# Last-edge count pieces interleaved with expert tiles, own scores ahead of the first scan, and expert outputs folded into differences

## The edit

The sign steps of each ScalarE count piece are cut into parts and put behind the ScalarE work of expert tiles 17 to 31, five tiles a piece; TensorE multiplies the VectorE pieces behind tiles 20, 24 and 29, the ScalarE pieces behind tiles 22, 27 and 32, and transposes the two bounds behind tile 31. The count is finished behind tile 32 and stored and loaded ahead of the expert stores from 31 on. VectorE places a third instead of a half of the slots ahead of its last count piece, and computes the nodes' own scores (`graph_start`) ahead of the first scan. The bias pass over `ye` becomes `fold_experts`: bias added to all four, expert 0 subtracted from the other three, the residual added to expert 0; `combine` then multiplies experts 1 to 3 alone by their gates and adds them to that.

```diff
+        TILES = [17, 5, 5, 5]
+        DVE_AT, ACT_AT, ENDS_AT = [20, 24, 29], [22, 27, 32], 31
...
-        def count_steps_act(act, i):
+        def count_steps_act(act, i, lo, hi):
...
-            if i >= 2:
+            if i >= 2 and lo == 0:
                 act.wait_ge(t_used, i - 1)
...
-            for d in range(THI):
+            for d in range(lo, hi):
                 m = act.activation(hl[:, d], codes, ACT.Sign, bias=iota[:, d:d + 1], scale=-1.0)
-            m.then_inc(t_ok, 1)
+            if hi == THI:
+                m.then_inc(t_ok, 1)
...
-        def add_bias(v, e):
-            v.tensor_tensor(ye[:, e], ye[:, e], mid(b2r[:, e, :], SLOTS), ALU.add)
+        def fold_experts(v):
+            for e in range(EXPERTS):
+                v.tensor_tensor(ye[:, e], ye[:, e], mid(b2r[:, e, :], SLOTS), ALU.add)
+            v.drain()
+            for e in range(1, EXPERTS):
+                v.tensor_tensor(ye[:, e], ye[:, e], ye[:, 0], ALU.subtract)
+            v.drain()
+            v.tensor_tensor(ye[:, 0], ye[:, 0], h0[:, :, :], ALU.add)
+            v.drain()
...
         def combine(v, i):
...
-            for e in range(OWN):
+            for e in range(1, OWN):
                 v.tensor_tensor(prod[:, e, at, :], ye[:, e, at, :], bc(gates[:, at, e], H), ALU.mult)
-            v.drain()
-            v.tensor_tensor(prod[:, 0, at, :], prod[:, 0, at, :], h0[:, at, :], ALU.add)
             v.drain()
             for e in range(1, EXPERTS):
                 if e == OWN:
                     v.wait_ge(fin_prod[i], 1)
-                m = v.tensor_tensor(prod[:, 0, at, :], prod[:, 0, at, :], prod[:, e, at, :], ALU.add)
+                m = v.tensor_tensor(prod[:, 0, at, :], (ye if e == 1 else prod)[:, 0, at, :], prod[:, e, at, :], ALU.add)
                 v.drain()
...
# SyncE
-            for k in range(9 * EXPERTS):
+            for k in range(ACT_AT[-1] - 1):
+                expert_store(sp, k)
+
+            sp.wait_ge(hsum_ok, 1)
+            sp.dma_start(last_tab[0:NODES].rearrange("(a b) -> a b", b=DLO), hsum[:, :]).then_inc(hsum_st, 16)
+            sp.wait_ge(hsum_st, 32)
+            sp.dma_start(lastc[:, :], last_tab.rearrange("(p s) -> p s", s=SLOTS)).then_inc(hsum_in, 16)
+            for k in range(ACT_AT[-1] - 1, 9 * EXPERTS):
                 expert_store(sp, k)
...
-            sp.wait_ge(hsum_ok, 1)
...
# ScalarE
-            for k in range(9 * EXPERTS + 1):
+            for k in range(TILES[0]):
                 expert_act(act, k)
             for i in range(len(ACT_PIECES)):
-                count_steps_act(act, i)
-            steps_to_counts_act(act)
+                n = TILES[i + 1]
+                for q in range(n):
+                    k += 1
+                    expert_act(act, k)
+                    count_steps_act(act, i, THI * q // n, THI * (q + 1) // n)
+            for k in range(sum(TILES), 9 * EXPERTS + 1):
+                expert_act(act, k)
+                if k == ACT_AT[-1]:
+                    steps_to_counts_act(act)
+
             act.wait_ge(a_req, 1)
+            act.activation(n4[:, 0:2], n4[:, 0:2], ACT.Exp).then_inc(a_done, 1)
+            act.wait_ge(a_req, 2)
             exp_edges(act, 0, LEAST_COLS)
...
# TensorE
             for k in range(9 * EXPERTS + 1):
                 expert_tile(pe, k)
-            for i in range(len(DVE_PIECES)):
-                count_side_pe(pe, i)
-                if i == 1:
+                if k in DVE_AT:
+                    count_side_pe(pe, DVE_AT.index(k))
+                if k in ACT_AT:
+                    count_steps_pe(pe, ACT_AT.index(k))
+                if k == ACT_AT[-1]:
+                    steps_to_counts_pe(pe)
+                if k == ENDS_AT:
                     pe.wait_ge(upper_ok, 1)
...
-                count_steps_pe(pe, i)
-            steps_to_counts_pe(pe)
...
# VectorE
             nodes_dst(v)
-            chunk_dst(v, 0, SLOTS // 2)
+            chunk_dst(v, 0, SLOTS // 3)
+            count_side_dve(v, 2)
+            chunk_dst(v, SLOTS // 3, SLOTS)
             upper_dve(v)
-            count_side_dve(v, 2)
-            chunk_dst(v, SLOTS // 2, SLOTS)
+            graph_start(v, 16, 1)
+            score_constants(v)
             v.wait_ge(first_in, 16 * LEAST_COLS)
             scan_scores(v, 0, LEAST_COLS)
-            scan_sums(v, 0, LEAST_COLS, 1)
-            graph_start(v, 16, 2)
-            score_constants(v)
+            scan_sums(v, 0, LEAST_COLS, 2)
             v.wait_ge(ye_in, 16 * EXPERTS)
-            for e in range(EXPERTS):
-                add_bias(v, e)
+            v.wait_ge(res_in, 16)
+            fold_experts(v)
```

More of the change, by code:

```diff
@@ L537, in count_side_dve @@
             v.drain().then_inc(h_ok, 1)
-        def count_steps_act(act, i):
-            if i == 0:
+        def count_steps_act(act, i, lo, hi):
+            if i == 0 and lo == 0:
                 act.wait_ge(codes_ok, 1)
@@ L1745, in _ @@
                 sp.dma_start(ye[:, e], ye_rows[:, e]).then_inc(ye_in, 16)
-            sp.wait_ge(hsum_ok, 1)
-            sp.dma_start(last_tab[0:NODES].rearrange("(a b) -> a b", b=DLO), hsum[:, :]).then_inc(hsum_st, 16)
-            sp.wait_ge(hsum_st, 32)
-            sp.dma_start(lastc[:, :], last_tab.rearrange("(p s) -> p s", s=SLOTS)).then_inc(hsum_in, 16)
             first_rows = first_tab.rearrange("(p l) f -> p l f", l=LEAST_COLS)
@@ L1832, in _ @@
             evacuate_T(act, LAYERS + 2)
-            for k in range(9 * EXPERTS + 1):
+            for k in range(TILES[0]):
                 expert_act(act, k)
             for i in range(len(ACT_PIECES)):
-                count_steps_act(act, i)
-            steps_to_counts_act(act)
+                n = TILES[i + 1]
[7 more added lines that the diff above has]
+                    steps_to_counts_act(act)
             act.wait_ge(a_req, 1)
+            act.activation(n4[:, 0:2], n4[:, 0:2], ACT.Exp).then_inc(a_done, 1)
+            act.wait_ge(a_req, 2)
             exp_edges(act, 0, LEAST_COLS)
-            act.wait_ge(a_req, 2)
-            act.activation(n4[:, 0:2], n4[:, 0:2], ACT.Exp).then_inc(a_done, 1)
             act.wait_ge(a_req, 3)
@@ L2085, in _ @@
             scan_sums(v, LEAST_COLS, CW, 3)
-            v.wait_ge(res_in, 16)
             v.wait_ge(upper_in_ok, upper_want)
```

## The computation

```
h = (x_flat @ W_gat).reshape(M, HEADS, NUM_EXPERTS)
src = jnp.concatenate([edge_index[0], loops])      # indices past the last node are clamped
dst = jnp.concatenate([edge_index[1], loops])
e = jax.nn.leaky_relu(a_src[src] + a_dst[dst], negative_slope=0.2)
e_max = jax.ops.segment_max(e, dst, num_segments=M)
ee = jnp.exp(e - e_max[dst])
denom = jax.ops.segment_sum(ee, dst, num_segments=M)
agg = jax.ops.segment_sum(h[src] * (ee / (denom[dst] + 1e-16))[:, :, None], dst, num_segments=M) + b_gat
scores = _layernorm(agg, ln_gamma, ln_beta).reshape(M, HEADS, NUM_EXPERTS).mean(1)
topk_s, topk_i = jax.lax.top_k(scores, TOP_K)
w = jax.nn.softmax(topk_s, axis=-1)
for ei in range(NUM_EXPERTS):
    g = jnp.where(topk_i == ei, w, 0.0).sum(-1)
    hh = jax.nn.gelu(x @ W1[ei] + b1[ei], approximate=False)
    out = out + g[..., None] * (hh @ W2[ei] + b2[ei])
h = h + out
```

## Baseline

| what | before |
|---|---|
| time, median of 3 (lowest to highest) | 617.16 us (616.95 to 618.75) |
| the profiled execution's own time / its span | 613.87 us / 611.9 us |
| PE / DVE / ACT / POOL busy | 58% / 81% / 40% / 59% |
| granted TensorE clock, mean | 0.645 |

### One profiled run, no edit

How to read it: one execution, slowest core, us unless ns; L and a number is a source line. 1 busy time by engine, 2 the same in 40 slices (tenths; PEclk the granted TensorE clock), 3 DMA queues, 4 the chain that set the end, 5 groups by cost and what they waited for, 6 DMA issues and landing times.

```text
span 611.9 us, 7984 instructions
## 1 busy us (share of the span) xinstructions
PE 353.2 (58%) x2188; PEld 269.7 (44%) x2188; DVE 494.5 (81%) x1577; ACT 247.3 (40%) x604; POOL 359.3 (59%) x551
## 2 busy tenths in 40 slices
PE   0668988755456656408789999999816640000000
PEld 0662358755455646408646555565716640000000
DVE  4997889699999999997778999900199998597886
ACT  0112011043585848457523222222699961001422
POOL 3070000699999999910047777777767777186710
PEclk9998555766859787858855555555658555555555
DMA  9500000020000000002053332333201119702110
GB/s 261 118 3 1 0 2 1 36 104 1 0 2 1 1 2 0 2 1 55 18 141 52 46 44 40 44 45 45 38 9 11 12 11 256 143 8 59 11 39 34
DMA packets 39146, 25.93 MB, mean 42 GB/s; under 512 B 33130, under 2 KB 37179, under 8 KB 37815
## 3 DMA queue, kind: packets, MB, share of 16 engines
q1 hardware_dynamic: 31047, 22.68, 13.6%
q0 software_dynamic: 6304, 2.43, 6.1%
q10 hardware_dynamic: 1744, 0.25, 0.3%
HBM read 13.99 MB, written 11.35 MB: 41 GB/s over the span
## 4 chain that ended last, share of the span: by engine, by line
PE 34%; DVE 33%; ACT 14%; DMA 6%; DVEq 5%; POOL 3%; issue 3%; SPq 0%; ACTq 0%; POOLq 0%
PE wide L637 11%; ACT spread_room L553 10%; PE wide L646 10%; DVE oh L1221 9%; PE wide L1940 4%; POOL key L995 3%; DMA last_tab<-hsum 3%; DVE xc L887 3%; DVE s L884 2%; DVE key L1070 2%; DVE u L897 2%; PE bank L751 2%; DVE s L891 1%; DVE key L1066 1%; ACT sq L709 1%
## 5 line engine op out<-in xcount | busy, mean ns | idle before, releaser
L912 POOL DMA_INDIRECT late<-node_tab,srci x164 | 157.5, 960 | 101.9 <-issue 101.9
L646 PEld LDWEIGHTS wide<-w,oh 128*128 128x128 f32 x264 | 58.8, 327 | 48.4 <-issue 46.0
L935 POOL TENSOR_SCALAR spread_room<-spread_room,key 128x128 f16<-128x128 f16 x160 | 77.6, 505 | 1.6 <-issue 1.6
L637 PE MATMUL wide<-uT,w 64*128 64x512 f32 (+1 forms) x72 | 67.4, 1067 | 1.2 <-DVEq L2059 1.2
L932 POOL TENSOR_SCALAR late<-spread_room,key 128x128 f16<-128x128 f16 x160 | 66.1, 433 | 2.0 <-issue 2.0
L646 PE MATMUL wide<-w,oh 128*128 128x64 f32 x264 | 65.5, 428 | 0.8 <-ACT oh L685 0.8
L718 PE MATMUL wide<-eye,u 128*128 128x128 f32 x112 | 24.2, 401 | 71.3 <-DVE u L897 63.7
L553 ACT ACTIVATE spread_room<-wlin,iota 128x160 bf16<-128x160 bf16 x198 | 63.2, 414 | 0.0
L1221 DVE SCALAR_TENSOR_TENSOR oh<-iota,late 128x128 f16<-128x128 f32 x160 | 58.3, 428 | 0.0
L718 PEld LDWEIGHTS wide<-eye,u 128*128 128x128 f32 x112 | 21.2, 213 | 73.4 <-DVE u L897 65.6
L685 ACT ACTIVATE oh<-wide,b1c 128x512 f32<-128x512 f32 (+1 forms) x36 | 23.3, 651 | 57.5 <-PE wide L637 57.5
(11 more groups left out here) (354 smaller groups left out, 942.9 us busy)
## 6 DMA issues: line engine op xcount, KB each, us to landing
spread_room<-ye_tab SPq DMA_DIRECT2D x4, 1056.0 KB, 11.8
ye_tab<-oh SPq DMA_DIRECT2D x64, 64.0 KB
late<-node_tab,srci POOLq DMA_INDIRECT x164, 3.0
spread_room<-in_x SPq DMA_DIRECT2D x4, 576.0 KB, 9.9
late<-in_edge_index SPq DMA_DIRECT2D x2, 1024.0 KB, 6.2
tab_save<-tabs SPq DMA_DIRECT2D x1, 2048.0 KB, 6.3
scan_tab<-late SPq DMA_DIRECT2D x1, 1536.0 KB, 6.6
h<-h_tab SPq DMA_DIRECT2D x1, 1056.0 KB
```

The source lines that it names most:

```text
L637: pe.matmul(wide[:, (k % 2) * 512:(k % 2) * 512 + n], w1[lo:lo + 64, e, :], rhs, start=True, stop=True).then_inc(hid_mm, 1)
L646: last = pe.matmul(wide[:, (2 + b) * 512 + H * r4:(2 + b) * 512 + H * r4 + H], hidT[:, b, P * r4:P * r4 + P], w2[:, e, :], start=True, sto ...
L912: pool.indirect_dma_start(gath[:, l, :], None, node_tab, bass.IndirectOffsetOnAxis(ap=srci[:, l:l + 1], axis=0)).then_inc(signal, 16)
L935: pool.tensor_scalar(hi_rows[:, j, :], hi_rows[:, j, :], khi[:, c + j:c + j + 1], 0.0, ALU.mult, ALU.add)
```

## Measured

Change in run time: -2.6%.

The changed kernel takes 601.38 us (median of 4, 600.67 to 602.39) against 617.52 us (median of 4, 616.95 to 618.75): ratio 0.9737, 95% interval 0.9716 to 0.9758, so 16.1 us less. The traces can therefore account for about 11.3 of the 16.1 us. The rest is spread between executions and no trace shows where it lies.

The account below looks back on a forecast made before the run. The prediction took GpSimd's source gathers, busy until 521.7 us, to cap the gain from moving the count among the tiles. It summed -11.7 - 4.6 + 1 to about -15 us, giving 602 us, range 594 to 611.

Parts of the forecast that it names:

- GpSimd free earlier: Upper end gathers: GpSimd is busy with source gathers until 521.7 us, so they can start at most 11.7 us earlier.
- shorter combines: Two closing combines on VectorE: each loses one multiplication and one addition, about 1.15 us each, -4.6 us.
- the fold: VectorE, mostly under the gathers: eight passes add 9 us of work, charged 1 us net, with up to 8.
- The main cause: Expert tiles: signs go into tiles 17 to 31, removing 63.2 us behind them and VectorE's 43.5 us of idling.
- The cap: After the first scan: not all gain reaches the end; GpSimd's source gathers until 521.7 us limit it to 11.7 us.
- The tiles: Expert tiles: ScalarE needs about 5.3 us a tile against TensorE's 3.9, so they end near 482 to 488, not 436.
- The way to slower: Expert tiles wait out their signs, half the count products do not hide; tiles end near 516, about 629 us; slower 0.05.

## Review

### Why the prediction was right

The forecast was 602 us, by a sum of -11.7 us (GpSimd free earlier), -4.6 us (shorter combines) and +1 us (the fold); 601.38 us was measured. The main cause was named rightly, but the terms of the sum were mis-sized and made up for one another: the two traces show 11.3 us of the 15.3 that the sum gives, and the rest of the measured 16.1 us lies in no trace. That the forecast came within 1 us is luck.

- **The main cause is the place of the count among the expert tiles.** With only that part of the change the kernel took 602.28 us against 617.04 (ratio 0.9751), where the full change has 0.9737. Before, ScalarE wrote 63.2 us of sign steps behind the last tile, and VectorE stood idle 43.5 us until its first count piece had been multiplied. With VectorE's pieces among the tiles and the signs alone put back behind them, the kernel took 624.48 us, slower than before: the signs then start 17 us later, behind tiles that wait for VectorE's pieces, and VectorE waits 42 us in its first scan for exponentials that stand behind them on ScalarE. Moved among the tiles, the signs fit beside TensorE's work, and the first scan ends at 500.8 us instead of 524.2.

- **The cap is GpSimd's chain of gathers, as predicted.** The first scan gained 23.4 us, the trace's end 11.3. VectorE now waits 15.68 us for the last source rows. With the own scores put back behind the first scan, the fold started 7.45 us later, this wait fell to 8.22 us, the second scan began at the same 535.20 us and the kernel took 601.50 us.

- **The step "the upper end gathers can start 11.7 us earlier" was mis-sized.** They started at 533.13 us instead of 533.36. The wait of 11.7 us ahead of them is gone, but the prediction took the end of the source gathers as fixed at 521.7, and they ended 11.1 us later: the fold, eight passes over the expert outputs, now stands beside them, and eight gathers took 19.6 us instead of 10. About half of that is the old bias pass, four of the eight, which delayed upper gathers before. What came in place of the 11.7 us lies further back: the upper gathers no longer run beside passes over the expert outputs, and the lower ones do not wait 3.26 us for the second scan's store, so that the last gather starts 8.3 us earlier and VectorE's closing part for slots 0 to 15 (the lower part) 8.9 us earlier (576.77 instead of 585.63).

- **The two combines were put at -4.6 us; the size was right, but not all of it counts.** From the start of the lower part to the end the trace has 23.8 us instead of 26.3, so -2.4. The upper part was 2.6 us shorter too, but the lower rows landed 0.88 us after it had ended, so that part of it became a wait; the rest lies within the 8.9 us by which the lower part starts earlier. So -8.9 and -2.4 make the 11.3 us between the two traces. The medians differ by 16.1; the other 4.8 us are the distance of the two profiled executions from their medians and are not explained.

- **The fold was put at +1 us net, up to 8; it is about even.** With the new order and the old bias pass and combine the kernel took 601.74 us, the same. There, four gathers are slow instead of eight, and the last gather starts 4.7 us earlier, but the longer upper combine then ends last and the longer lower one takes another 2.4 us. With the fold alone in the old order the kernel took 624.67 us, 7.8 us more, because there the passes delay the second scan and its store.

- **The tiles were estimated to end at 482 to 488 us; they ended at 470.3**, and the first scan at 500.8 instead of 508 to 514. The estimate kept TensorE's 3.9 us a tile; as the last section shows, the expert products became shorter (111.8 us together instead of 132.9), which can account for the difference but was not tried apart. By the trace it did not change the time: VectorE waits 15.68 us for source rows behind the first scan and the fold, more than the 7 to 13 us by which that scan came early.

- **The way to slower** (tiles ending near 516 because the signs do not hide) did not happen, although ScalarE did wait for TensorE between the tiles, 4.66 us at the longest.

### What to carry to other kernels

Work that one engine does alone behind a stage can go into the gaps that it has inside that stage, even if the stage gets longer by it: here the tiles end 34 us later and the kernel is 2.6% faster. Before adding up what such a move frees, follow the chain on to the next engine in line, which caps the gain, and ask what will stand beside that engine's work in its new place. And undo each part of a change by itself: of the four rearrangements made here one alone took 602.28 us, where all four take 601.38.

### What the runs showed of the hardware

**Elementwise passes on VectorE hold up GpSimd's indirect gathers.** A gather takes 0.94 us and starts every 1.25 us; beside adds and subtracts of 2,112 float32 elements a partition, both operands in SBUF and back to back, it took about 1.96 us and started every 2.27 us, which is the length of one such pass (9.17 us for four). This held for source gathers and for end gathers alike. The Trainium skill, "SBUF — State Buffer", section "Who interferes with whom", says that a VectorE instruction with two SBUF inputs contends with a GpSimd instruction that reads SBUF, through shared ports that are an exclusive lock. A gather reads its row numbers from a tile in SBUF, and the trace agrees as far as whole passes go. It does not for all such instructions: with the passes cut in halves some gathers still took 2.03 us and others 0.94, and beside the combine's passes of 1,088 elements, with both operands in SBUF too, gathers stayed at 0.94 to 1.06 us. Why those let gathers through was not tried.

**TensorE's clock rose with the count products among the tiles.** Before, with TensorE busy nearly all of the time (128.5 of 130 us), the granted clock was 0.50 over the tile stage from 306 to 436 us, the lower level, 1.2 GHz. A stretch of this stage before, then the same stretch after and three short ones inside it (start and end, length, busy time and count of each engine, granted clock, DMA share and rate):

```profile
370.00:403.00 33.00, 33.00 (x86) 19.62 (x86) 27.06 (x181) 9.37 (x19) 25.08 (x27) 0.50 0.31 45
```

```profile
370.00:403.00 33.00, 28.73 (x232) 20.59 (x232) 31.70 (x211) 31.16 (x94) 25.45 (x25) 0.73 0.24 32
378.00:382.00 4.00, 3.15 (x15) 2.06 (x14) 3.80 (x24) 4.00 (x14) 2.87 (x4) 0.50 0.22 26
382.00:386.00 4.00, 4.00 (x69) 4.00 (x66) 4.00 (x31) 4.00 (x14) 3.09 (x4) 0.69 0.19 26
386.00:390.00 4.00, 4.00 (x41) 3.12 (x40) 4.00 (x31) 3.87 (x13) 3.09 (x4) 1.00 0.34 47
```

The sign steps begin at 370.24 us and spread the tiles out, but the clock stays at 0.50. It rises only with the first count product, 96 bf16 matmuls from 381.70 to 387.86 us, and is at 1.00 from 386, the upper level, 2.4 GHz. The same happens again at the products from 409.08 and 426.95 us: 0.50 ahead of them, 1.00 behind them. In between it falls back where TensorE waits for ScalarE's signs: from 422 to 426 us it is 0.51. The signs are not needed for the rise: with the signs behind the tiles and VectorE's count products still among them, the clock was 0.71 from 370 to 403 us.

The first products of the experts took 898 ns on average instead of 1,067. With the signs behind the tiles, a pair of these products took 1.05 us late in the stage, at a clock of 0.87, against 2.00 before. Expert products that come behind a count product thus cost TensorE less than the same products back to back. Why the expert products alone, which are in float32, left the clock at 0.50 with TensorE busy, no run here shows.
